# Attention and routed experts on one core: keys and q of groups 0 and 1 by direct copies, the last block's tail by token tile

**Trace summary.** How to read it: one execution, slowest core, us unless ns; L and a number is a source line. 1 busy time by engine, 2 the same in 40 slices (tenths; PEclk the granted TensorE clock), 3 DMA queues, 4 the chain that set the end, 5 groups by cost and what they waited for, 6 DMA issues and landing times.

```text
span 772.1 us, 12316 instructions
## 1 busy us (share of the span) xinstructions
PE 703.3 (91%) x4492; PEld 314.9 (41%) x4492; DVE 600.0 (78%) x1191; ACT 518.9 (67%) x1033; POOL 107.6 (14%) x114
## 2 busy tenths in 40 slices
PE   7999999999999999999999999999999998857950
PEld 4744433333333444443334354434344432345530
DVE  3278899999999888999898899989878974455420
ACT  3545488888888887777888877787766889430200
POOL 0222100000501000003010000301000301253560
PEclk9999799999999999999999999999999999988995
DMA  6775581030401101010211010103000631593235
GB/s 162 212 141 180 124 111 29 1 92 2 138 24 35 31 0 30 1 30 2 71 45 29 2 29 2 29 4 111 6 25 2 200 129 34 188 309 99 39 31 112
DMA packets 42808, 54.86 MB, mean 71 GB/s; under 512 B 7098, under 2 KB 33739, under 8 KB 42364
## 3 DMA queue, kind: packets, MB, share of 16 engines
q1 hardware_dynamic: 39084, 47.97, 22.8%
q0 software_dynamic: 2576, 5.25, 3.6%
q10 hardware_dynamic: 1088, 0.85, 0.5%
HBM read 35.36 MB, written 18.24 MB: 69 GB/s over the span
## 4 chain that ended last, share of the span: by engine, by line
PE 75%; DVE 10%; ACT 5%; DMA 4%; issue 2%; POOL 1%; SPq 0%; POOLq 0%
PE ps_v L1486 23%; PE ps_a L1382 17%; PE ps_s L1501 15%; DVE cmax L1079 4%; PE ps_s L1334 4%; PE ps_a L1430 3%; PE ps_a L1425 3%; PE ps_s L1637 2%; ACT region L973 2%; PE ps_s L1357 1%; PE ps_a L1396 1%; PE ps_s L1322 1%; DVE cand_space L1225 1%; DMA ctx_sb<-in_ctx_t 1%; PE ps_a L1436 1%
## 5 line engine op out<-in xcount | busy, mean ns | idle before, releaser
L1079 DVE TENSOR_REDUCE cmax<-ps_a 128x1 f32<-128x512 f32 x768 | 483.1, 684 | 60.3 <-PE ps_a L1382 56.0
L973 ACT ACTIVATE region<-ps_s 128x512 f32<-128x512 f32 (+1 forms) x543 | 289.1, 601 | 75.4 <-PE ps_s L1501 74.1
L1501 PE MATMUL ps_s<-rows 50*128 50x512 f32 (+1 forms) x807 | 287.2, 445 | 7.0 <-ACT region L973 4.2
L1382 PE MATMUL ps_a<-rows 48*128 48x512 f32 x768 | 272.7, 449 | 2.8 <-DVE cmax L1079 1.9
L1382 PEld LDWEIGHTS ps_a<-rows 48*128 48x128 f32 x768 | 124.2, 187 | 131.4 <-DVE cmax L1079 107.8
L1501 PEld LDWEIGHTS ps_s<-rows 50*128 50x128 f32 (+1 forms) x807 | 127.6, 182 | 120.2 <-ACT region L973 76.2
L973 ACT ACTIVATE split_own<-ps_s 128x512 f32<-128x512 f32 (+1 forms) x264 | 142.5, 601 | 34.2 <-PE ps_s L1501 33.8
L1486 PE MATMUL ps_v<-region 128*17 128x512 f32 (+1 forms) x1112 | 147.2, 601 | 2.0 <-ACT region L973 2.0
L1486 PE MATMUL ps_v<-split_own,region 128*17 128x512 f32 (+1 forms) x552 | 72.7, 598 | 1.0 <-ACT split_own L973 1.0
L778 POOL TENSOR_SCALAR std<-moments 128x4 f32<-128x4 f32 x3 | 0.7, 231 | 279.0 <-DVE moments L1023 279.0
L1322 PE MATMUL ps_s<-zeros 128*128 128x256 f32 x96 | 26.2, 437 | 12.4 <-DVE finalists L1225 10.6
(11 more groups left out here) (165 smaller groups left out, 501.3 us busy)
## 6 DMA issues: line engine op xcount, KB each, us to landing
region<-in_ew SPq DMA_DIRECT2D x10, 1024.0 KB, 11.0
rows<-q_scr SPq DMA_DIRECT2D x32, 128.0 KB, 2.8
rows<-k_scr SPq DMA_DIRECT2D x6, 400.5 KB, 12.7
rows<-q_scr SPq DMA_DIRECT2D x32, 64.0 KB, 2.9
odd_sum<-zeros SPq DMA_DIRECT2D x1, 2048.0 KB, 8.0
out<-x SPq DMA_DIRECT2D x4, 512.0 KB, 6.3
out<-odd_sum POOLq DMA_DIRECT2D x1, 2048.0 KB, 13.1
att_raw<-pv_raw SPq DMA_DIRECT2D x60, 32.0 KB, 2.0
```

The costliest lines, as they stand in the source:

```text
L973: act.activation(probs(s, kt)[0:keys, h, :], score_bank(s, j)[0:keys, :], ACT.Exp, scale=SCALE).then_inc(exp_done, 1)
L1079: dve.reduce_max(into[:, h % 2, h // 2, t, c:c + 1], bank, AX.X).then_inc(a_free, 1)
L1382: pe.matmul(ps_a[:, A_BANK[i], :], scores_of(q_rows[s.g][rows, h // 2, t * 128:(t + 1) * 128]), scores_of(k_rows[s.g][rows, h // 2, c * 51 ...
L1501: pe.matmul(score_bank(s, j)[0:keys, :], scores_of(k_rows[s.g][rows, h // 2, kt * 128:kt * 128 + keys]), scores_of(q_rows[s.g][rows, h // ...
```

**Old kernel.**

| | us |
|---|---|
| three runs | 774.82, 778.15, 781.66 |
| the profiled execution, its own time | 774.02 |
| its span | 772.1 |
| PE busy | 703.3 (91%) |
| DVE busy | 600.0 (78%) |
| ACT busy | 518.9 (67%) |
| POOL busy | 107.6 (14%) |
| mean granted clock of TensorE, share of full | 0.968 |

**Task.**

```python
# x (2048, 256), ctx (1601, 192), 16 heads of 16, 16 experts, top 64 tokens of each expert
q = (layernorm(x) @ Wq + bq).reshape(B, N, 16, 16)
k = (ctx @ Wk + bk).reshape(B, M, 16, 16)
v = (ctx @ Wv + bv).reshape(B, M, 16, 16)
attn = softmax(einsum('bnhd,bmhd->bhnm', q, k) / 4)
att = einsum('bhnm,bmhd->bnhd', attn, v).reshape(B, N, 256)
x = x + tanh(g_xattn) * (relu(att @ W1 + b1) @ W2 + b2)
t = layernorm(x)
vals, idx = top_k(softmax(t @ Wg + bg, axis=tokens).T, 64)
h = relu(t[idx] @ w1[e] + b1[e]); h = relu(h @ w2[e] + b2[e]); h = h @ w3[e] + b3[e]
x = x + tanh(g_ffn) * zeros.at[idx].add(h * vals)
```

**Patch.**

- Keys and q of groups 0 and 1 (first block for q) no longer go to DRAM: SP issues 12 copies of keys and 6 of q for each group, from SBUF to SBUF, in two spans of the keys. The projection weights' columns are permuted on the host so that the source rows of a group are 32 adjacent partitions. Groups 2 and 3 and the later q still go through DRAM.
- SP's order: copies of group 0, q of group 0, x of blocks 1 and 2, keys of group 1, a store, q of group 1, stores, x of block 3, stores, rows of ones, stores.
- The high and low parts of the copied keys get a place of their own, and the ring of split buffers shrinks from six to four.
- The prologue runs 12 of 13 values before the first ahead chunk; the last value and projection 4 go between the chunks, units go only behind odd chunks, and the 14 filler products ahead of the first chunk become two each behind chunks 1, 3 and 5. The x statistics of blocks 1 and 2 go between VectorE's ahead reductions.
- In the last block the second layer, the sum with x, statistics, norm, transpose, copy, logit and bias go one token tile (128) at a time, in place of two halves and whole blocks; the 10 fillers between them go.

```diff
...
-FIRST_Q, NORMAL_AFTER = 5, 7
-LATE_MOMENTS = {8 + 2 * t: (NB - 1, t) for t in range(QT)}
-GPSIMD_ORDER = [("inverse", 0), ("split", 4), ("inverse", 1), ("inverse", 2), ("split", 6), ("inverse", 3)] + [
-    ("split", c) for c in range(7, NPROJ)]
+FIRST_Q, NORMAL_AFTER, EARLY_VALUES = 5, 7, 12
+LATE_MOMENTS = {at + 2 * t: (b, t) for b, at in ((1, 8), (2, 18), (3, 28)) for t in range(QT)}
+GPSIMD_ORDER = [("inverse", 0), ("split", 4), ("inverse", 1), ("split", 6), ("split", 7), ("split", 8), ("inverse", 2),
+                ("split", 9), ("inverse", 3)] + [("split", c) for c in range(10, NPROJ)]
 ON_VECTOR = [c for c in range(NPROJ) if c not in ON_GPSIMD]
-SPLIT_BUFS = 6
+SPLIT_BUFS = 4
+KEY_SPANS = [(0, CHUNKS[2][0]), (CHUNKS[2][0], SP - CHUNKS[2][0])]
+SPAN_OF = {c: PROJ[c][2] // CHUNKS[2][0] for c in range(NPROJ) if PROJ[c][:2] == ("k", 0)}
...
-SPLITS_IN = {"probs0": [12], "probs1": [13], "probs2": [14, 15], "pv_raw": [10, 11]}
-
...
+AWAKE_AT = (1, 3, 5)
+SPLITS_IN = {"probs2": [12, 13], "pv_raw": [14, 15]}
...
         SPLIT = [(buf[:, 0:QB], buf[:, QB:2 * QB], buf[:, 2 * QB:3 * QB])
-                 for buf in (p_flat[:, 0:4 * QB], p_flat[:, 4 * QB:8 * QB], split_own[:, 0, :], split_own[:, 1, :])]
+                 for buf in (split_own[:, 0, :], split_own[:, 1, :])]
...
+        key_parts = [p_flat[:, j * SP:(j + 1) * SP] for j in range(2)]
+
+
+        q_scr = [dram(f"q_scr{m}", [4, 2, PG * DH, T], F32) for m in range(2)]
+        k_scr = dram("k_scr", [4, 2, PG * DH, SP], F32)
...
+            if c in SPAN_OF:
+                return key_parts[j][:, PROJ[c][2]:PROJ[c][2] + n]
             return SPLIT[c % SPLIT_BUFS][1 + j][:, 0:n]
...
-            def relay_keys(g, c0, n):
-
-                m, p0 = g // 2, g % 2 * PG
+            def wait_split(c):
+
+                if c in ON_VECTOR:
+                    sp.wait_ge(split_v, ON_VECTOR.index(c) + 1)
+                else:
+                    sp.wait_ge(split_g, ON_GPSIMD.index(c) + 1)
+
+            def direct(g, into, high, low, order, done):
+
                 for side in range(2):
-                    src = k_scr[m][side * PM + p0:side * PM + p0 + PG, :, :, c0:c0 + n]
-                    row = side * HALF
-                    sp.dma_start(k_rows[g][row:row + DH, :, c0:c0 + n],
-                                 src[:, 0, :, :].rearrange("a d n -> d a n")).then_inc(k_relaid[g], 16)
-                    sp.dma_start(k_rows[g][row + DH:row + 3 * DH, :, c0:c0 + n],
-                                 src.rearrange("a j d n -> (j d) a n")).then_inc(k_relaid[g], 16)
-
-            def relay_k(g):
+                    rows = slice(side * HALF + g % 2 * PG * DH, side * HALF + (g % 2 + 1) * PG * DH)
+                    for j, which in enumerate(order):
+                        at = side * HALF + j * DH
+                        sp.dma_start(into[at:at + DH, :, :], (low if which else high)[rows, :]).then_inc(done, 16)
+
+            def copy_keys(g, span):
+
+                c0, n = KEY_SPANS[span]
+                for c in SPAN_OF:
+                    if SPAN_OF[c] == span:
+                        wait_split(c)
+                high, low = (key_parts[j][:, c0:c0 + n] for j in range(2))
+                direct(g, k_rows[g][:, :, c0:c0 + n], high, low, (0, 0, 1), k_copied[g][span])
+
...
-                relay_keys(g, 0, SP)
-
-            def relay_first_keys(c):
-
-                sp.wait_ge(stored[c], 32)
...
+            def first_q(g):
+
+                wait_split(FIRST_Q)
+                direct(g, q_rows[g], part(FIRST_Q, 0, QB), part(FIRST_Q, 1, QB), (0, 1, 0), q_loaded[g])
...
                 sp.dma_start(logit_scr[:, bass.ds(b.block(scale=QB), QB)],
                              logits[:, bass.ds(b.block(scale=QB), QB)]).then_inc(logit_stored, 16)
 
-            store(0)
-            store(1)
-            relay_first_keys(0)
+            copy_keys(0, 0)
+            copy_keys(0, 1)
+            first_q(0)
             load_x(1)
-            store(2)
-            relay_first_keys(1)
             load_x(2)
-            store(3)
-            relay_first_keys(2)
-            store(FIRST_Q)
-            relay_first_keys(3)
-            sp.wait_ge(stored[FIRST_Q], 32)
-            load_q(Step(0))
+            copy_keys(1, 0)
+            copy_keys(1, 1)
+            store(4)
+            first_q(1)
+            store(6)
             load_x(3)
+            for c in range(7, 10):
+                store(c)
             load_ones()
-            store(4)
-            relay_k(1)
-            load_q(Step(1))
-            for c in range(6, NPROJ - 2):
+            for c in range(10, NPROJ - 2):
                 store(c)
...
 
+            def buffer_free(c):
+
+                if c == FIRST_Q:
+                    for g in range(2):
+                        act.wait_ge(q_loaded[g], DIRECT_DMAS)
+                elif c in SPAN_OF:
+                    act.wait_ge(split_v, ON_VECTOR.index(c) + 1)
+                else:
+                    act.wait_ge(stored[c], 32)
...
                     values(i)
+            for g in range(2):
+                for span in range(2):
+                    act.wait_ge(k_copied[g][span], DIRECT_DMAS)
+
...
+            def deviation(t):
+
+                act.wait_ge(ln_mean, (NB - 1) * QT + NB * QT + t + 1)
+                act.activation(std[:, t:t + 1], moments[:, t, 1:2], ACT.Sqrt, bias=eps[:, :]).then_inc(ln_std, 1)
+
+            for t in range(QT - 1):
+                deviation(t)
+            copy_rows(0)
+            copy_rows(1)
+            deviation(QT - 1)
+            copy_finalists(0)
+            copy_finalists(1)
+            copy_rows(2)
+            copy_rows(3)
+            copy_finalists(2)
+            copy_finalists(3)
+            for t in range(QT):
+                at = last.block(scale=QB) + t * 128
+                act.activation(logits[:, at:at + 128], logit_bank[32 * t:32 * t + EX, 0:128], ACT.Identity,
+                               bias=bg_sb[0:EX, :]).then_inc(logits_copied, 1)
...
             x_normal(0)
             for c in ON_VECTOR[1:5]:
                 split(c)
-            for b in range(1, NB - 1):
-                x_moments(b)
 
             def row_max(i):
...
-            for name in MLP_UNITS:
-                unit(past, name)
-                if name.startswith("w2_"):
-                    router_stats(last, int(name[3]))
-            for half in range(2):
-                router_norm(last, half)
-
-
-
-            dve.wait_ge(last_logits, 1)
+
+            def last_sum(t):
+
+                before = (NB - 1) * QT + NB * QT + t
+                if t == 0:
+                    dve.wait_ge(x2_free, 16 * (NB - 1) + 1)
+                    dve.wait_ge(ln_out, before)
+                    dve.wait_ge(x_biased, T // 128)
+                dve.wait_ge(w2_filled, t + 1)
+                dve.scalar_tensor_tensor(out=x2[:, t, :], in0=tail_banks[t][:, 0:D], scalar=gate[:, 0:1],
+                                         in1=x_in[:, (NB - 1) * QT + t, :], op0=ALU.mult, op1=ALU.add
+                                         ).then_inc(sum_done, 1)
+                dve.wait_ge(sum_done, t + 1)
+                dve.bn_stats(stats[:, t, :], x2[:, t, :]).then_inc(ln_stat, 1)
+                dve.wait_ge(ln_stat, before + 1)
+                dve.bn_aggr(moments[:, t, :], stats[:, t, :]).then_inc(ln_mean, 1)
+
+            def last_norm(t):
+
+                if t == 0:
+                    dve.wait_ge(xn2_free, 16 * (NB - 1) + 1)
+                dve.wait_ge(ln_std, t + 1)
+                dve.reciprocal(rstd[:, t:t + 1], std[:, t:t + 1]).then_inc(ln_rstd, 1)
+                dve.wait_ge(ln_rstd, 2 * NB - 1 + t + 1)
+                dve.tensor_scalar(xn2[:, t, :], x2[:, t, :], moments[:, t, 0:1], rstd[:, t:t + 1],
+                                  ALU.subtract, ALU.mult).then_inc(ln_out, 1)
+
+            last_sum(0)
+            last_norm(0)
+            last_sum(1)
+            last_sum(2)
+            last_norm(1)
+            last_sum(3)
+            last_norm(2)
+            last_norm(3)
+            dve.wait_ge(last_logits, QT)
...
+                elif what == "awake":
+                    stay_awake(i, ps_v)
                 else:
-                    if i == 0:
-                        pe.wait_ge(proj_free, 6 + KT)
-                        stay_awake(14)
...
-            for name in MLP_UNITS:
-                if name.startswith("w2_"):
-                    unit(past, name)
-            stay_awake(10)
-            for name in LN_UNITS:
-                unit(past, name)
-
-
-            pe.wait_ge(spare_free, len(ORDER))
+
+            def last_w2(t):
+
+                if t == 0:
+                    pe.wait_ge(spare_free, len(ORDER))
+                for k in range(4):
+                    last = pe.matmul(tail_banks[t][:, 0:D], hidden[:, k, t * 128:(t + 1) * 128], w2_sb[:, k, :],
+                                     start=k == 0, stop=k == 3)
+                last.then_inc(w2_filled, 1)
+
```

(138 more changed lines are left out.)

14 lines of the change are left out of this document (5 added, 9 removed).

**After the run.** Slower: a run takes 0.6% more time than it did.

| | before | after |
|---|---|---|
| median of 20 runs each, us | 775.77 | 780.57 |
| lowest and highest | 772.38 to 782.99 | 777.51 to 784.51 |
| ratio after / before, 95% interval | | 1.006 (1.0040 to 1.0081) |
| span of the profiled execution | 772.1 | 779.6 |

A forecast was written before the change was run, and what follows sets the result against it. TensorE was taken to bound the kernel almost everywhere except the start. Gains of 5.5 us at the start and 4.0 in the tail sum to 9.5, from 778.15 to about 768.5 us, range 762 to 775.

The forecast's parts named there:

- The way to end slower: Prologue: SP's small copies each hold the queue over 1.5 us, giving about 787 us; slower by over 1% had chance 0.06.
- the forecast's 29 us: Prologue: the last of group 0's 18 copies lands near 29 us, before the values end.
- some 9.5 us earlier: Prologue: values become the bound, end near 32 us, and the first row maximum starts some 9.5 us earlier.
- Given back between the first row maximum and the first score: That stretch: 4.4 us of moved TensorE work and 3.3 us of VectorE statistics overlap, costing 4 us.
- 5.5 us that the start should have won: Start: the first score moves from 88.8 to about 83.3 us, 5.5 us won.
- They stay won: Attention steps: the 5.5 us won at the first score last, as TensorE is busy throughout.
- 4 us won: Last block's tail: by token tile, about 4.5 us follow the last product instead of 8.4, 4 us won.

**Why the prediction was wrong.**

**The main cause, which the prediction did not look at: the shape of the stores.** The prediction counted what the new copies, the start and the tail change, and left the price of everything that still goes through DRAM as it was. That silent step is the one that failed. To let the copies read 32 adjacent partitions, the change permutes the projections' columns and with them the DRAM scratch. Projected q of all blocks (but the first block's for groups 0 and 1) and the keys of groups 2 and 3 still go there, now into 4 x 32 rows instead of 8 x 16. A store then moves at 0.26 to 0.27 of the 16 DMA engines and about 100 GB/s; before it was 0.53 and about 200. The Trainium skill gives the rule in "DMA: Bandwidth & Descriptors", section "Why a DMA increments its semaphore by 16 and not by 1": the number of engines is the largest up to 16 that divides the slowest dimension (that is not 1) of both sides. The traces agree, as 0.26 and 0.53 of 16 are close to 4 and 8.

From 55 to 100 us the transfers never catch up. An issue that took SP 0.56 to 0.66 us takes up to 3. One store of 256 KB lands 8.9 us after its issue, and ScalarE waits 6.7 us for the buffer, one of a ring of four, that it frees. SP stands at the next store, whose data come out of that buffer, with the transfer of the negated row maxima behind it in its order. They are ready at 83 us, the first is issued at 88 and the last lands at 99.5, and the first score needs them. TensorE does 0.4 us of work between 90 and 100 us.

With the scratch rows made 128 deep ("wide stores" from here on; the loads back are cut into three per side in place of two) and the order of SP's work left alone, the first score came at 87.3 us instead of 99.6 and the kernel took 774.9 us instead of 780.6. With only the narrow layout put into the kernel before, it took 802.6 us instead of 775.2. Moving the transfers of the rows of ones away from in front of these stores left the time at 780.6. TensorE ran at half clock from 60 to 75 us in that trace, so it does not show whether the order adds to the loss while stores are slow. With fast stores the order cost nothing that shows.

**How much that explains.** Between the forecast (9.5 us faster) and the result (4.8 us slower) lie 14.3 us. Wide stores give back 5.7 of them, so the stores are the reason that the kernel became slower, and not the whole miss: with wide stores it is as fast as before (774.9 and 775.2), not faster. The other 8.6 us lie in the start, in what is given back after it, and in how little of the gain lasts to the end. These steps follow below.

**The price of the small copies: the danger was sought in the wrong transfers.** The way to end slower that the prediction named was SP's copies holding the queue for over 1.5 us each. The copies from SBUF to SBUF were issued at 0.65 us each, 18 of them from 18.3 to 29.8 us, and did not delay the row maxima: TensorE went from the values straight into them. The last of them landed later than the forecast's 29 us, near 33 by an estimate from its issue at 29.2 us and the median of 3.4 us that copies of its size took, just ahead of the values' end. What held SP were the old stores in a new shape.

**The start, "some 9.5 us earlier": 7.4 us.** The values did become the bound, as said, but ended at 34.3 and not 32 us. The key projections in front took 8.91 us in place of 7.33; the clock granted from 15 to 20 us was 0.77 in place of 0.94. In the run with the rows of ones moved, where it was 1.00, the first row maximum started at 32.5. So this part of the miss goes with the clock, which the forecast took as unchanged.

**Given back between the first row maximum and the first score, "4 us": 6.7, measured with wide stores.** The kernel before needs 46.5 us by TensorE's timeline for that stretch, the one with wide stores 53.2. The term was 2.7 us short. Two of its prices were low: the fillers were put at 0.45 us for each product, and the trace has 1.06 us for a pair, 3.2 us for six; the moved projection was put at a value's 0.87 us, and its two pairs of products took 0.68 us each, 1.36 in all. That is 1.0 us. The rest is waits. Part of the overlap between TensorE's and VectorE's new work did not come about: VectorE's statistics of x hold 3.3 us of the chain in this stretch (6.2% of it), where before they held 0.7 (1.4%). Neither load alone sets the time: without the six fillers the stretch took 51.2 us, 2.0 less, and with the statistics moved forward 0.4 us were won up to 65 us. So of 5.5 us that the start should have won, 0.8 us is left at the first score even with wide stores.

**"They stay won".** The prediction carried the gain at the first score whole to the end, as TensorE is busy throughout the steps. It did not stay. The kernel with wide stores leads the kernel before by 0.8 us at the first score, trails it by 1.3 at the end of the first step and by 3.0 at the last block's first layer, leads by 1.0 at the first top-64 round after its shorter tail, and loses 2.8 us in the experts: its span is 773.7 against 772.1 us. The losses at both ends lie where its clock is lower: granted 0.54 against 0.71 from 86 to 100 us, and 0.53 against 1.00 from 711 to 717. But 2 us of this is spread between executions: the kernel with the new tail alone, whose prologue is that of the kernel before, also ended its first step 2.1 us later (126.7 against 124.6). Why the clock falls where it does stays open.

**"4 us won" in the tail: right in the trace.** From the second half of the first layer to the first top-64 round it took 16.1 us after and 20.1 before. With the tail alone the kernel took 772.1 us against 775.2; the interval of the ratio, 0.9937 to 1.0013, fits 3 to 4 us and does not prove it.

**Sum, before against after.** Between the two profiled executions the first score is 11.5 us later; the steps carry it (11.1 us at the last block's first layer); the tail takes 4.0 off (7.2 us at the first top-64 round); the span ends 7.5 us longer. The medians differ by 4.8 us, as the profiled execution before was one of the faster ones (774.0 with 775.8 as median). The forecast started from 778.15 us, the median of three runs, 2.4 us above that of twenty.

**Why wide stores give 5.7 us and not the 12.3 they win at the first score.** Against the kernel after, the gain shrinks to 10.4 us at the end of the first step: both kernels start it at half clock, but the one with wide stores stays there longer. Over the next twelve steps another 1.0 us goes, then 1.3 up to the last block's first layer, and 2.8 in the experts, where its first three groups of eight products ran at 1.60, 1.90 and 1.90 us against 1.0. The last three figures of a row are the granted clock, the DMA share and GB/s. With wide stores, whose first score is at 87.3 us:

```profile
90.00:100.00 10.00, 10.00 (x50) 4.48 (x52) 6.52 (x13) 5.88 (x13) 0.00 (x0) 0.56 1.06 138
100.00:120.00 20.00, 19.66 (x135) 7.49 (x127) 19.43 (x35) 16.46 (x33) 0.00 (x0) 1.00 0.45 57
```

and the kernel after, whose first score is at 99.6:

```profile
100.00:105.00 5.00, 5.00 (x23) 2.42 (x21) 4.17 (x7) 4.04 (x8) 0.00 (x0) 0.50 0.91 225
100.00:120.00 20.00, 20.00 (x121) 8.35 (x122) 17.09 (x29) 15.48 (x31) 0.00 (x0) 0.85 0.89 179
```

These are one profiled execution of each; that the experts run slowly at first in most runs of this kernel was not tested.

**What to carry to other kernels.**

When a layout is changed for one set of transfers, look up the leading dimension of every other transfer that uses the same tensor: here 8 to 4 halved the stores' rate and cost 12.3 us at the first score, more than the 7.4 us that the new copies won. A DMA share that is flat over tens of microseconds at a simple fraction of 16 was the sign of it. And read what stands behind a busy queue in the issuing engine's order; here it was 16 KB of negated row maxima that TensorE waited for. Before an experiment on one trace is read, look at the granted clock in the stretch that is compared.

**What the runs showed of the hardware.**

- Stores of projected q (256 KB) and keys (200 KB) from 128 partitions into DRAM ran at some 90 to 105 GB/s (share 0.26 to 0.27) with a leading dimension of 4 at the destination, about 200 GB/s (0.53) with 8, and mostly 320 to 410 GB/s (0.9) with 128. Rate over share is about 25 GB/s for each busy engine in all three, an estimate from these figures.
- SP's time for an issue grew when stores were under way all the time: the rows of ones took 0.61 us each (median) before and 1.05 us, at most 2.23, behind the slow stores; with wide stores the eight took 5.28 us again, as before. The 4 KB transfers of negated maxima, issued from 88.1 to 92.5 us behind the slow stores, were in place 6.9 us after the last issue.
- The granted clock of TensorE is at its lower level (0.50) for some 8 us or more in the prologue or first step of every kernel here, at places that differ: 85 to 90 us before (0.50; TensorE was busy for 4.3 of the 5 us ahead of it), 60 to 75 us with the ones moved forward (0.50, after a stretch with 2.4 of 5 us busy), 85 to 95 with wide stores (0.51, after 4.0 of 5 us). Two products of a projection took 2.0 us there and 1.05 at the upper level. In this kernel it makes gains of 1 to 2 us hard to see in one trace.
